# Row halves for the transposes and masks of causal attention and of narrow cross attention

### What does this kernel compute?

```python
scores = jnp.einsum('bqhd,bkhd->bhqk', q * scale, k) + bias        # l0a: bias is 0 or float32 min (causal)
attn_weights = jax.nn.softmax(scores, axis=-1)
attn_output = jnp.einsum('bhqk,bkhd->bqhd', attn_weights, v)
...
attn = jnp.einsum('bqhd,bkhd->bhqk', q_blhd, k_blhd) / jnp.sqrt(jnp.asarray(HD, dtype=x_bld.dtype))   # l1a
attn = jax.nn.softmax(jnp.where(mask, attn, neg_inf), axis=-1)
...
attn = jnp.einsum('bhqd,bhkd->bhqk', q, k) * scale                 # l2x, l3x; l2x clips to +-10000
attn = jax.nn.softmax(attn, axis=-1)
```

### What was edited?

- Transposes in the four stages are done in halves of 64 rows: the upper 64 queries go to one bank and the lower 64 to another, each as a matmul of 64 rows with 64 columns. A pair of key blocks fills two banks (each half full for a single block); VectorE copies the upper half's bank, ScalarE the lower half's.
- The causal mask becomes, for each head, two bf16 matmuls of 64 rows and 64 columns. Heads one and two of a set lie in different row halves, as do three and four: their scores use 64 rows, of which 32 are zero in the keys. For that the keys are kept twice, once with the odd and once with the even blocks of 32 rows zeroed, the second copy made by VectorE; the order of the heads becomes 0, 2, 1, 3.
- The scores of a head wait for the exponential of that head's bank alone. The transposes wait for all four exponentials. The second key pair is turned after the next scores.
- VectorE takes the maximum of head three, then copies the first turned bank, then takes the maximum of head four.
- The matmuls that spread the inverted sums, and l1a's next query projection, go between two scores, an iteration later than before.
- In the narrow cross stages `keys_own` holds 8 instead of 4 masked copies for each batch. Three constants (later, parity, rows8) and one bf16 cast are new.

```diff
+HEAD_OF = (0, 2, 1, 3)
...
-        for i in range(SETS + 2):
-            if 0 <= i - 1 < SETS:
-                for kt in range((i - 1) % NQ + 1):
-                    use(self.turn, (i - 1, kt))
-            if self.ends_group(i - 2):
-                use(self.share, (i - 2) // group_sets)
-            if self.projects(i):
-                use(self.ahead, (i + 3) // NQ)
+        for i in range(SETS + 3):
+            if self.ends_group(i - 3):
+                use(self.share, (i - 3) // group_sets)
+            for pair in range(key_pairs(i - 1) if 0 <= i - 1 < SETS else 0):
+                for half in range(2):
+                    use(self.turn, (i - 1, 2 * pair + half))
+                if pair == 0 and self.projects(i - 1):
+                    use(self.ahead, (i + 2) // NQ)
         self.turns_end = at
...
-def quad_scores(nc, pe, m, a, n, heads, q, k, q_ready):
+def quad_scores(nc, pe, m, a, n, heads, q, k, q_ready, between=None):
 
     b, j, qt = quad_set(n)
     q_ready(pe, b, j, qt)
-    wait(pe, m.quad_exp, GROUP * (a.sets0 + n) - (GROUP - 1 - heads[1] if n else 0))
     keys = (qt + 1) * P
     for g in heads:
+        wait(pe, m.quad_exp, GROUP * (a.sets0 + n) - (GROUP - 1 - g if n else 0))
         nc.tensor.matmul(m.ps[g][:, 0:keys], q(g, b, j, qt), k(g, b, keys), start=True, stop=False)
-    for g in heads:
-        nc.tensor.matmul(m.ps[g][:, keys - P:keys], m.ident_bf[:, :], m.future_bf[:, :], start=False,
-                         stop=True).then_inc(m.quad_scores, 1)
+        if between and g == heads[0]:
+            between()
+    for part in range(2):
+        for g in heads:
+            own, at = half_rows(g % 2), keys - P + 64 * part
+            last = nc.tensor.matmul(m.ps[g][:, at:at + 64], m.later_bf[own, part, :], m.ident_bf[own, own], start=False,
+                                    stop=part == 1)
+            if part == 1:
+                last.then_inc(m.quad_scores, 1)
+def quad_turn(nc, pe, m, a, n, pair):
+    banks = [turn_bank(pe, m, a.turn[n, 2 * pair + half]) for half in range(2)]
+    blocks = pair_keys(n, pair)
+    for kt in blocks:
+        for g in range(GROUP):
+            for half in range(2):
+                own, at = half_rows(half), (kt % 2 * GROUP + g) * 64
+                last = nc.tensor.transpose(banks[half][:, at:at + 64], m.quad_p[own, n % 2, g, kt * P:(kt + 1) * P],
+                                           m.ident[own, own])
+                if kt == blocks[-1] and g == GROUP - 1:
+                    last.then_inc(m.quad_turned, 1)
 
...
     quad_scores(nc, pe, m, a, 0, (0, 1), q, k, q_ready)
-    for i in range(SETS + 2):
+    for i in range(SETS + 3):
+        shared = (lambda: share((i - 3) // a.group_sets)) if a.ends_group(i - 3) else None
         if i < SETS:
-            quad_scores(nc, pe, m, a, i, (2, 3), q, k, q_ready)
+            quad_scores(nc, pe, m, a, i, (2, 3), q, k, q_ready, shared)
+        elif shared:
+            shared()
         if i < len(RAMP):
             ramp(i)
         n = i - 1
         if 0 <= n < SETS:
-            for kt in range(n % NQ + 1):
-                bank = turn_bank(pe, m, a.turn[n, kt])
-                for g in range(GROUP):
-                    if kt == 0:
-                        pe.wait_ge(m.quad_exp, GROUP * (a.sets0 + n) + g + 1)
-                    last = nc.tensor.transpose(bank[:, g * P:(g + 1) * P], m.quad_p[:, n % 2, g, kt * P:(kt + 1) * P],
-                                               m.ident[:, :])
-                last.then_inc(m.quad_turned, 1)
+            pe.wait_ge(m.quad_exp, GROUP * (a.sets0 + n) + GROUP)
+            quad_turn(nc, pe, m, a, n, 0)
         if i + 1 < SETS:
-            quad_scores(nc, pe, m, a, i + 1, (0, 1), q, k, q_ready)
+            quad_scores(nc, pe, m, a, i + 1, (0, 1), q, k, q_ready,
+                        (lambda: ahead((i + 2) // NQ)) if a.projects(i - 1) else None)
+        if 0 <= n < SETS and key_pairs(n) > 1:
+            quad_turn(nc, pe, m, a, n, 1)
         n = i - 2
...
+                    h = HEAD_OF[g]
+                    last = nc.tensor.matmul(m.ps[O_BANK][32 * h:32 * h + 32, qt * P:(qt + 1) * P], values(h, b, j, kt),
-                pe.wait_ge(m.quad_spread, m.inverted0[a.name] + group + 1)
-                bank = turn_bank(pe, m, a.share[group])
-                for t in range(NQ):
-                    last = nc.tensor.matmul(bank[:, t * P:(t + 1) * P], m.quad_wide[:, group % 2, t, :], m.ident[:, :],
-                                            start=True, stop=True)
-                last.then_inc(m.quad_turned, 1)
-        if a.projects(i):
-            group = (i + 3) // NQ
-            project(turn_bank(pe, m, a.ahead[group]), group).then_inc(m.quad_turned, 1)
-
-
...
+def quad_take(copy, eng, m, a, n, u):
+    pair, half = divmod(u, 2)
+    blocks = pair_keys(n, pair)
     wait(eng, m.quad_values, a.sets0 + n - 1)
-    bank = turn_filled(eng, m, a.turn[n, kt])
-    copy(m.quad_pt[:, n % 2, kt, :], bank).then_inc(m.quad_taken[a.turn[n, kt][0]], 1)
+    bank = turn_filled(eng, m, a.turn[n, u])
+    copy(m.quad_pt[:, n % 2, blocks[0]:blocks[-1] + 1, :].rearrange("p k (g a q) -> p (k g) a q", a=2, q=64)[:, :, half, :],
+         bank[:, 0:len(blocks) * S // 2].rearrange("p (k q) -> p k q", q=64)).then_inc(m.quad_taken[a.turn[n, u][0]], 1)
...
-        taken = [kt for kt in range(n % NQ + 1) if kt % 2 == 1] if 0 <= n < SETS else []
+        taken = [2 * pair + 1 for pair in range(key_pairs(n))] if 0 <= n < SETS else []
...
-            maxima(i, (2, 3))
+            maxima(i, (2,))
+        if 0 <= n < SETS:
+            quad_take(nc.vector.tensor_copy, dve, m, a, n, 0)
+        if i < SETS:
+            maxima(i, (3,))
         if a.ends_group(n):
             dve.wait_ge(m.quad_exp, GROUP * (a.sets0 + n) + GROUP)
             invert(n // a.group_sets).then_inc(m.quad_inverted, 1)
-        if 0 <= n < SETS:
-            for kt in range(0, n % NQ + 1, 2):
-                quad_take(nc.vector.tensor_copy, dve, m, a, n, kt)
         if i + 1 < SETS:
             maxima(i + 1, (0, 1))
+        if 0 <= n < SETS and key_pairs(n) > 1:
+            quad_take(nc.vector.tensor_copy, dve, m, a, n, 2)
...
-                q=lambda g, b, j, qt: m.head_qs[own(g), j, b * S + qt * P:b * S + (qt + 1) * P],
-                k=lambda g, b, keys: m.k_t[own(g), b * S:b * S + keys],
+                q=lambda g, b, j, qt: m.head_qs[half_rows(g % 2), j, b * S + qt * P:b * S + (qt + 1) * P],
+                k=lambda g, b, keys: m.head_keys[g // 2][half_rows(g % 2), b * S:b * S + keys],
...
+    for j in range(2):
+        copied(m, dve, f"l0k{j}")
+        bank = read(m, dve, f"l0k{j}", 1)
+        nc.vector.tensor_scalar(m.head_keys[1][:, j * S:(j + 1) * S], bank[:, :], m.parity[:, 1:2], w["bk_odd"], ALU.mult,
+                                ALU.add).then_inc(emptied(m, f"l0k{j}"), 1)
...
+            if a.by_rows:
+                nc.scalar.activation(to.rearrange("p h (a q) -> p a h q", a=2),
+                                     m.psum[0:nk, 4:6, :].rearrange("p a (h q) -> p a h q", h=8),
+                                     ACT.Copy).then_inc(m.cross_taken, 1)
+            else:
+                nc.scalar.activation(to, m.psum[0:nk, 4:6, :].rearrange("p g (h q) -> p (g h) q", q=P),
+                                     ACT.Copy).then_inc(m.cross_taken, 1)
...
-                q=lambda g, b, j, qt: m.latent_q[own(g), j, b * S + qt * P:b * S + (qt + 1) * P],
-                k=lambda g, b, keys: m.latent_t[own(g), b * S:b * S + keys],
+                q=lambda g, b, j, qt: m.latent_q[half_rows(g % 2), j, b * S + qt * P:b * S + (qt + 1) * P],
+                k=lambda g, b, keys: m.latent_t[g // 2][half_rows(g % 2), b * S:b * S + keys],
...
+    for j in range(2):
+        copied(m, dve, f"l1al{j}")
+        bank = read(m, dve, f"l1al{j}", 1)
+        nc.vector.tensor_scalar(m.latent_t[1][:, j * S:(j + 1) * S], bank, m.parity[:, 1:2], None,
+                                ALU.mult).then_inc(emptied(m, f"l1al{j}"), 1)
...
-                    rows = own(2 * half + x)
+                    rows = slice(64 * x, 64 * x + 64)
                     last = nc.tensor.matmul(m.ps[2 * (k % 2) + x][:, 0:GROUP * SC], m.q_t[rows, b * S + qt * P:b * S + (qt + 1) * P],
-                                            m.keys_own[rows, b, 0:GROUP * SC], start=True, stop=True)
+                                            m.keys_own[rows, b, half * GROUP * SC:(half + 1) * GROUP * SC], start=True, stop=True)
...
-                    last = nc.tensor.transpose(m.ps[4 + h // 4][0:SC, (h % 4) * P:(h % 4 + 1) * P],
-                                               m.xp[:, n % XP_BUFFERS, h * SC:(h + 1) * SC], m.ident[:, :])
+                    for low in range(2):
+                        rows = slice(64 * low, 64 * low + 64)
+                        last = nc.tensor.transpose(m.ps[4 + low][0:SC, h * 64:(h + 1) * 64],
```

(84 more changed lines are left out.)

26 lines of the change are left out of this document (12 added, 14 removed).

### Where does the old version spend its time?

The page is one execution under the profiler, slowest core; times in us unless marked ns, Lnnn a source line. Parts: engine busy times, 40 slices in busy tenths (PEclk is TensorE's granted clock), DMA queues, the critical chain, the costliest instruction groups (busy, mean ns, idle before and its releaser), DMA issues. The chain is left out here.

```text
span 1512.2 us, 27644 instructions
## 1 busy us (share of the span) xinstructions
PE 1418.1 (94%) x10790; PEld 890.2 (59%) x10790; DVE 955.7 (63%) x1911; ACT 674.3 (45%) x1651; POOL 346.3 (23%) x372
## 2 busy tenths in 40 slices
PE   8999999999999998998998988989998999999996
PEld 6665574644666656566786857674444555664434
DVE  6676372644366655645668337668888887677755
ACT  4776244324267654524420324533556777750002
POOL 4000031100101010010421202027777665600001
PEclk9999899999899999999999999999999999999998
DMA  3000000421000000000011302010110101399980
GB/s 126 2 2 2 3 2 0 154 72 42 15 2 2 2 2 17 1 20 4 2 60 78 126 11 83 2 43 15 42 42 28 30 15 26 64 223 254 253 213 15
DMA packets 24062, 79.13 MB, mean 52 GB/s; under 512 B 4808, under 2 KB 6646, under 8 KB 23552
## 3 DMA queue, kind: packets, MB, share of 16 engines
q1 hardware_dynamic: 23072, 74.26, 18.0%
q10 hardware_dynamic: 864, 3.15, 0.8%
HBM read 72.11 MB, written 1.08 MB: 48 GB/s over the span
## 5 line engine op out<-in xcount | busy, mean ns | idle before, releaser
L193 PE MATMUL psum<-ident 128*128 128x128 f32 x1392 | 175.7, 284 | 13.0 <-DVE var L143 5.6
L193 PEld LDWEIGHTS psum<-ident 128*128 128x128 f32 x1392 | 167.4, 198 | 20.9 <-DVE var L143 6.6
L475 ACT ACTIVATE pt<-psum,quad_max 128x128 f32<-128x128 f32 (+3 forms) x256 | 133.6, 525 | 68.4 <-DVE quad_max L513 64.4
L184 POOL TENSOR_TENSOR rstd<-var,minus_half 128x4 f32<-128x4 f32 x30 | 30.7, 1023 | 574.5 <-DVE var L143 539.4
L513 DVE TENSOR_REDUCE quad_max<-psum 128x1 f32<-128x128 f32 (+3 forms) x256 | 113.5, 485 | 67.7 <-PE psum L404 67.4
L2733 PE MATMUL psum<-pt,slots 128*128 128x512 f32 x256 | 115.0, 604 | 3.5 <-DVE pt L2886 2.9
L2712 PE MATMUL psum<-slots,xn_t 128*128 128x512 f32 x256 | 113.9, 605 | 3.1 <-DVEq L2857 3.1
L2471 ACT ACTIVATE p<-psum,duo_max 128x512 f32<-128x512 f32 x128 | 86.9, 683 | 43.2 <-DVE duo_max L2506 43.1
L2801 ACT ACTIVATE pt<-psum,p 128x64 f32<-128x64 f32 x256 | 58.0, 393 | 72.5 <-POOL wide L2943 43.7
L2733 PEld LDWEIGHTS psum<-pt,slots 128*128 128x128 f32 x256 | 48.0, 192 | 69.6 <-issue 50.8
L2506 DVE TENSOR_REDUCE duo_max<-psum 128x1 f32<-128x512 f32 x128 | 82.3, 684 | 10.0 <-PE psum L2382 7.8
(11 more groups left out here) (505 smaller groups left out, 2794.1 us busy)
## 6 DMA issues: line engine op xcount, KB each, us to landing
pt<-scratch_out_gates SPq DMA_DIRECT2D x32, 256.0 KB, 12.2
heads<-scratch_out_gates SPq DMA_DIRECT2D x24, 256.0 KB, 14.5
slots<-in_s_l0f SPq DMA_DIRECT2D x8, 514.0 KB, 3.3
wide<-scratch_gates SPq DMA_DIRECT2D x8, 512.0 KB, 7.5
slots<-in_s_l3v SPq DMA_DIRECT2D x8, 512.0 KB, 3.3
context_v<-scratch_out_gates SPq DMA_DIRECT2D x16, 256.0 KB, 18.3
slots<-in_s_l3o ACTq DMA_DIRECT2D x6, 512.0 KB, 10.2
weights<-in_w_l1a SPq DMA_DIRECT2D x1, 2624.0 KB, 9.4
```

Of the source, the lines that this page charges most:

```text
L193: nc.tensor.matmul(m.ps[bank][:, 0:P], m.ident[:, :], m.ident[:, :], start=True, stop=True, skip_group_check=True)
L475: nc.scalar.activation(m.quad_p[:, i % 2, g, 0:keys], m.ps[g][:, 0:keys], ACT.Exp, bias=m.quad_max[:, i % 2, g:g + 1], accum_out=sum_colum ...
```

### How long did it take before?

| | |
|---|---|
| time, median of 3 executions | 1516.36 us (1514.69 to 1518.23) |
| the profiled execution's own time | 1514.06 us |
| its span in the profile | 1512.2 us |
| TensorE matmul busy | 1418.1 us, 94% of the span |
| VectorE busy | 955.7 us, 63% |
| ScalarE busy | 674.3 us, 45% |
| 128x128 transposes of the causal stages (L422) | 640, the first at 24.4 us, the last at 557.4 us |
| transposes of the narrow cross stages (L1713) | 256, from 730.1 us to 990.2 us |

### What did the forecast say?

The prediction took TensorE to bound the causal stages. It counted 21 us gained there, less 3 to 4 us for key copies and about 1 us for wider narrow-stage keys: 17 us less, 1499 us, range 1484 to 1515 us.

### What happened to the run time?

Change in run time: -0.98%.

The changed kernel took 1501.16 us, the median of 4 executions (1499.67 to 1504.94), against 1516.59 us for the kernel before (4 executions). The ratio is 0.9902, with a 95% interval of 0.988 to 0.9925: 15.4 us faster. The profiled execution took 1504.94 us, the slowest of the four, and its span is 1503.1 us, 9.1 us less than before's.

A forecast was written before the change was run, and what follows sets the result against it.

The forecast's parts named there:

- TensorE bounds the causal stages: In l0a, TensorE busy 15.74 and 15.83 of 16 us; shortening its stream shortens the stage until the maximum-exponential loop binds.
- A pair of halves takes 0.055 to 0.08 us, where a full transpose takes 0.11 us, for 1.2 to 2.2 us a row: Causal transposes: halves on different rows overlap, saving 0.03 to 0.055 us on each of 40 a row, 1.2 to 2.2 us.
- The masks give 0.05 us a pair of heads: Causal masks, 0.28 us a pair before: about 0.05 us saved times 8, another 0.4 us a row.
- 1.3 us a row over 16 rows in both stages, 21 us: Both causal stages: net gain of transposes and masks after what waits and the copy take back, 21 us.
- The exponentials' wait for maxima and the copy before the fourth maximum take back part: Causal stages: ScalarE's wait for maxima and the copy before the fourth maximum reduce the gain, leaving 1.3 us a row.
- No gain in the narrow stages, since VectorE and ScalarE pace their steps, and about 1 us lost: Narrow stages: no gain expected, steps paced by VectorE and ScalarE; wider keys cost about 1 us.
- 3 to 4 us for the second key copy: VectorE's key copies ahead of both causal stages, two of about 0.69 us each, cost 3 to 4 us in both.
- The way to the other side, halves that don't overlap and take 0.08 us each, at 1545 us: Causal transposes: 80 halves at 0.08 us or more replace 40 at 0.11 us, about 1545 us; chance of slower 0.17.

### Why was the prediction right, and which of its steps failed?

The forecast was 1499 us (1484 to 1515) and the kernel took 1501.2 us after 1516.6 us: 15.4 us faster, where 17 us were summed. The stages are the causal self-attentions l0a and l1a, of 32 sets each (four heads, one tile of 128 queries), and the narrow cross-attentions l2x and l3x; a row is four sets. For l0a the sum held, though the masks' price was too small and a loss in the scores had no term; that the total came within 2 us is luck, since terms for l1a, the key copies and the narrow stages missed too, and the profiled executions differ by 9.1 us and not 15.4.

**The main cause.** The gain lies in TensorE's stream in the causal stages, where scores, masks and transposes now share one form, 64 rows by 128 weight columns, so that work on one half of the rows can run beside work on the other. l0a's loop (first to last weight load of its scores) fell from 121.2 to 111.0 us. Charging each matmul with the time by which it moves the end of TensorE's work further out, masks take 10.3 us less of it and transposes 12.6 us less, while scores take 8.1 us more, idle time 3.9 us more and the rest 0.7 us more. With the transposes alone put back to all 128 rows, the loops of l0a and l1a grew by 7.7 and 12.2 us and the kernel took 1533.6 us; with the mask alone put back to 128 rows they grew by 8.6 and 11.4 us, and it took 1525.4 us. Either part alone at full rows takes the whole gain of the loops, 11.5 us together, and more. So the parts don't add up: the gain needs both. That it needs them because no instruction over all rows may stand between the scores and the values is my reading of these runs.

**"TensorE bounds the causal stages": right.** It was busy 15.7 of 16 us. A shorter stream of TensorE shortened the stage, and waits for VectorE's copies came up: 5.8 us of them in l0a.

**A pair of halves takes 0.055 to 0.08 us, where a full transpose takes 0.11 us, for 1.2 to 2.2 us a row: right in size, too simple in path.** Sixteen halves take 0.71 us, where eight full transposes take 1.04 to 1.09 us, and the transposes' share of l0a falls by 1.6 us a row. But when the halves are ordered so that neighbours share their rows, and sixteen take 1.0 us, the loops grow by only 0.3 and 0.5 us, since the next scores start on the free rows. So a longer group costs next to nothing where other work fills the free rows. I had priced only the stream.

**The masks give 0.05 us a pair of heads: wrong, three times too small.** Their share of l0a falls by 10.3 us over 64 pairs, and putting the full masks back costs 20.0 us in the two loops over 128 pairs; both are 0.16 us each. I had priced a mask by its length alone and left out what stands around it. In the trace a matmul starts about 0.165 us before the modelled end of the one before it where the form stays, and 0.07 us where it changes; the before kernel changed form five times in a set, the changed kernel twice. By 0.095 us for each of three fewer that is an estimate of 9 us a loop. A pair of full-row masks is 0.05 us longer than the halves, and that is 3 us of a loop; the rest of the 8.6 and 11.4 us is not its length. Loss of overlap between rows and change of form come together in a full-row instruction; no run separates them.

**1.3 us a row over 16 rows in both stages, 21 us: right for l0a, wrong for l1a.** l0a gave 10.2 us, 1.3 us a row, and l1a 1.3 us in all. In l0a the masks' error was offset by the scores, which had no term. l1a ends a group with every row of sets, and the change puts its eight spreading matmuls and its query projection, all over 128 rows, between the scores of two heads. Those two heads had run side by side (four instructions in 0.92 us); split, two take 0.91 us and the other two come after. The scores' share of l1a rose by 17.8 us, of l0a by 8.1 us. With these matmuls issued after both scores, and nothing else changed, l1a's loop fell from 132.7 to 122.9 us and the kernel took 1490.3 us (ratio to before 0.9837, interval 0.979 to 0.9884). I read this move in the diff and gave it no price.

**The exponentials' wait for maxima and the copy before the fourth maximum take back part: not borne out.** ScalarE's idle time before the exponentials fell from 68.4 to 57.1 us. With the scores waiting for the exponentials by pairs of heads again and the copy after both maxima, the loops are 1.4 and 2.1 us longer, so the two together gain a little. Beneath that small sum lie two large terms that the prediction didn't have. Waiting head by head, the two heads start their scores together in 25 of l0a's 64 pairs instead of 62, and the scores take 56.0 us instead of 45.5; TensorE idles 6.7 us instead of 16.9.

**No gain in the narrow stages, since VectorE and ScalarE pace their steps, and about 1 us lost: wrong for l3x.** Its steps went from 40.5 to 36.5 us, and back to 40.5 us with these stages' old form; so TensorE's work is in the loop of those steps. l2x went from 42.7 to 45.0 us, because the granted clock fell to 0.50 there, as it did in five of six traces with the halves; in the sixth it held, and the same instructions took 40.8 us. Net, the two stages gave 1.7 us.

**3 to 4 us for the second key copy: too much, as far as can be seen.** The first scores of l0a come 0.8 us later (0.8 to 1.2 us in the seven traces with the copy). From l0a's end to l1a's first scores it is 1.9 us more, but this stretch includes other stages and takes 277.8 to 280.9 us over these traces, against 277.7 us before, so the copy's own price in l1a stays open.

**The way to the other side, halves that don't overlap and take 0.08 us each, at 1545 us, did not happen.** Halves on alternating rows start 0.032 us apart on average; ordered so that neighbours share their rows, sixteen take 1.0 us, which is still about 0.05 us from one to the next.

What stays open: whole times differ by 4 to 13 us more than their loops in several runs (1510.5 us for the reordered halves, whose loops are within 1 us). Part of that is seen in unchanged stages, in stretches of lower granted clock; why it falls in some kernels and not in others was not tested.

### What carries over to other kernels?

Look at TensorE's order of work for changes of form, not only at the sum of its lengths: compare each group's start with the end of the group before. Small helper matmuls (masks, spreading, projections) over all rows in the midst of row-tiled work cost more than their length here, and most between two that would run side by side (9.8 us in l1a); give them the same rows or move them to a border that exists anyway. A finer wait trades idle time for lost overlap: count how often matmuls that can run side by side still start together. When a change has several parts in one ordered stream, price where each instruction stands, and compare stretches within the traces before trusting a difference of some us in the whole.

### What did the runs show of the hardware?

- Where the form of a matmul (rows by weight columns) changes, the next starts 67 to 71 ns before the modelled end of the last; from mask to transposes, where it stays, it starts 160 to 167 ns before. These are medians in l0a, of seven kernels' traces for the change and of five for the other. The difference is about 0.095 us.
- With all work in halves of 64 rows, a head's masks and the first transposes, issued behind both heads' scores, started before the last score instruction of the other head (93.61 and 93.72 against 93.81 us).
- Two fp32 score matmuls on one half of the rows take 0.91 us at 384 keys, and four on both halves 0.92 us.
- Sixteen fp32 half transposes of 64 rows and 64 columns take 0.69 to 0.72 us with the rows alternating and 0.98 us one half of the rows after the other; the scores of a head on the free rows start meanwhile, 0.4 us before the last of them ends.
- The same 646 matmuls of l2x took 40.8 us at a granted clock of 1.00 and 45.0 us at a mean of 0.85. Before the clock fell to 0.50, which is 1.2 GHz of 2.4 GHz, TensorE was busy 2.40 of 4.00 us; the trace that kept 1.00 has the same stretch, 2.41 of 4.00 us, so what else it takes is open.
